# Stepwise LayerNorm statistics and five-piece output products in a two-layer transformer kernel on one core

## The chip, the core and the metric

One core of a Trainium2 chip runs the whole kernel. The metric is the device time of one execution in microseconds (us). The engines are PE (TensorE; its weight loads are PEld), DVE (VectorE), ACT (ScalarE), POOL (GpSimd) and the DMA queues that SP (SyncE) feeds. Each engine works through its own list of instructions in order and waits on semaphores for the others.

## What is computed

The input x has 4 batches of 1024 tokens of 256 channels, and a context has 77 rows of 192 channels for each batch. Two layers follow each other, each with a residual attention, a residual cross attention and a residual feed-forward part, and a LayerNorm stands ahead of each of the six:

```python
x = x + attn0(_layernorm(x));  x = x + cross0(_layernorm(x), ctx);  x = x + ffn0(_layernorm(x))
x = x + attn1(_layernorm(x));  x = x + cross1(_layernorm(x), ctx);  x = x + ffn1(_layernorm(x))
```

attn0 is a causal softmax attention with ALiBi, 16 heads of 16 channels. cross0 has 16 heads over 77 keys, ffn0 has ternary weights and activations cut to 8 bits. attn1 is a power attention (squared scores with gated decays), cross1 has 8 heads, and ffn1 rounds weights and activations to blockwise FP4. The LayerNorm has no weights: mean and variance of each token, then (x - mean) / sqrt(variance + 1e-5).

## The kernel before

**Tiles and streams.** A tile is 128 tokens, so a batch has NT = 8 tiles. X, all four batches, stays in SBUF. Two kinds of work are woven together: the attention of one batch (four groups of four heads, each in two halves of 512 queries), and the dense work of the batch before, which is cross attention and feed-forward, tile by tile through stages (`dense_steps`, `staged`). Dense stages of different tiles stand beside each other: `(6, 3)` runs stage 6 for the tile three behind.

**The planner.** `schedule` writes one list of steps, made once when the kernel is built. `merged` takes several streams of `(step, cost)`, each with a total and a stretch [begin, end] of the whole, and always emits the next step of the stream that has gone the least way. A step of cost 0 is followed at once by the next one of its stream. The costs are nanoseconds by their names and have no other effect than order. `walk` then goes through this one list for each engine and emits what that engine does for each step. So the list fixes the order on every engine, on the SP and POOL queues too, and an instruction that waits holds all later steps of its engine.

**PSUM.** Eight banks of 128 x 512 are handed out in the order of the list (`Places`): a step that fills a bank (`FILLS_A_BANK`) takes the next idle one, and `emptied_fill` says with which step it is free again. `x_out` and `f_down` take a bank with their first step and give it back with their last one.

**LayerNorm statistics.** `layer_norm_stats` (L1327 to L1353) runs on DVE as one burst: one BATCH_NORM_STATS2 for each tile (L1331), one BATCH_NORM_AGGREGATE for each (L1335), then twelve tiny operations on 128 x (number of tiles), each dependent on the one before and each with a wait for it (`after`, semaphore dve_own): add epsilon, two for the first guess of 1/sqrt, and three rounds of three (L1338, L1341, L1343, L1346, L1348, L1350). Four callers: `stats_a` ahead of an attention (8 tiles), `x_begin` through `x_stats` ahead of a cross attention (8 tiles, set "c"; in the last batch two halves of 4 tiles as a step of its own behind each half of the last group of heads), `b_begin` and `f_begin` ahead of a feed-forward (4 tiles at a time, 2 in the last batch, set "b"). All sets share the scratch ln_stats, ln_t and ln_v; each has means and 1/sqrt of its own. `normed` (L1357) uses them. In the list a burst is one step: `stats_a` has cost 0, `x_begin` has START_COST = 8000 ahead of the first tile of the dense stream, `b_begin` and `f_begin` have 300.

**Output products of the cross attention.** For a tile, `x_score` (PE L1187) gives the scores, `x_pT` (PE L918, ACT L2058) the transposed probabilities, and `x_out` (PE L1216) sums the products over the key pieces of 128: 16 x 77 keys are 10 pieces in layer 0, 8 x 77 are 5 in layer 1. Each piece is one matmul 128 x 256 in fp32, which the trace shows as two. A step has two pieces, so a tile has five steps (860 each by cost) or three (860, 860, 430), with steps of the attention between. With the last step DVE adds the bank to X (L1634). `f_down` is built the same way over the 6 pieces of the second FFN (L1293, DVE L1831).

**The last phase** merges three streams: the attention of the last batch over [0, 1], dense(1, 2) over [0, 1.05] and dense(1, 3) over [0.98, 1.7]. Dense(1, 3) uses memory of its own (xn_a, SQ, SK, xnT) and exponentials on ACT with sums (L2034).

Of the kernel before, what the change touches and what calls it, by code (L numbers as in the profile page):

```python
# [13 lines left out]
P = 128  # L14
# [189 lines left out]
def powers_steps(n):  # L204
    for half in range(2):
        yield ("v_decayed", n, half), 0
        for h in range(HG):
            yield ("diag_decay", n, half, h), 300
        before, last = None, half * TPB + 2
        for i, h in fills_of(half):  # L210
            yield ("power", n, half, i, h), 0
            if before:
                yield ("square", n, half, *before), 0
            before = (i, h)
            if h == (2 if i == last else HG - 1) and i >= 2:
                for kt in key_tiles(half, i - 2):
                    yield ("weigh", n, half, kt), 0
            yield ("pause",), 0.85 * HALF
        yield ("square", n, half, *before), 0
        for i in range(last - 1, last + 1):  # L220
            yield ("pause",), 400
            for kt in key_tiles(half, i):
                yield ("weigh", n, half, kt), 0
        yield ("out_both", n, half), 920
        yield ("near", n, half), 0
        yield ("far", n, half), 600
        if n == 2 * BATCH * NG - 1:
            yield ("x_stats", 1, n // NG % BATCH, half * TPB, (half + 1) * TPB), 0
# [32 lines left out]


def opening_steps():
    yield from merged((maxima_steps(0), MAXIMA, 0.40, 0.75), (values_steps(0, 0), VALUES, 0.0, 1.0))
    yield ("stats_a", 0, 1), 0
    yield from merged((exponentials_steps(0), EXPS, 0.0, 1.0), (maxima_steps(1), MAXIMA, 0.0, 0.85))


def second_layer_steps(b):
    n = (BATCH + b) * NG  # L270
    for g in range(NG):
# [6 lines left out]
        if g == 0 and b < BATCH - 1:  # L278
            yield ("stats_a", 1, b + 1), 0
# [57 lines left out]
def cross_pieces(l, b):  # L337
    nk = -(-XHEADS[l] * M // P)

    def pieces(t, stage):  # L340
# [46 lines left out]
def ffn1_pieces(b):  # L387
    nk = -(-FF1 // P)

    def pieces(t, stage):  # L390
# [20 lines left out]
        else:  # L411
            for k in range(0, nk, 2):
                yield ("f_down", b, t, k), 430 * min(2, nk - k)
# [3 lines left out]
def dense_steps(l, b):  # L417
# [20 lines left out]
    if not last:  # L438
        yield ("x_begin", l, b), START_COST
# [15 lines left out]
def schedule():  # L455
# [16 lines left out]
    order = [("stats_a", 0, 0)] + [step for step, _ in merged((front_steps(0, 0), FRONT0, 0.0, 1.0), (fold_steps(0, 0, 3), 3 * FOLD, 0.0, 1.0))]  # L472
    order += [("load", 0), ("load", 1)] + [step for step, _ in fold_steps(0, 3, 3)]
    for attention, cost_a, other, cost_b in phases:
# [3 lines left out]
                                         (dense_steps(1, BATCH - 1), cross1 + ffn1, 0.98, 1.7))]  # L478
    for t in (0, TPB):
        assert order.index(("x_stats", 1, BATCH - 1, t, t + TPB)) < order.index(("x_norm", 1, BATCH - 1, t))  # L480
# [14 lines left out]
def emptied_fill(step):  # L495
# [4 lines left out]
    if kind == "x_out":  # L500
        return (*step[:4], 0) if step[4] + 2 >= -(-XHEADS[step[1]] * M // P) else None
    if kind == "f_down":
        return (*step[:3], 0) if step[3] + 2 >= -(-FF1 // P) else None
# [97 lines left out]
def build(nc, x, ctxt, w, consts, out):  # L601
# [4 lines left out]
    with ExitStack() as ctx:  # L606
# [39 lines left out]
        ln_stats, ln_t, ln_v = sb("ln_stats", [P, NT, 6]), sb("ln_t", [P, NT]), sb("ln_v", [P, NT])  # L646
        stats_mem = {s: (ln_stats, sb(f"ln_mv_{s}", [P, NT, 2]), sb(f"ln_y_{s}", [P, NT]), ln_t, ln_v) for s in "abc"}
# [225 lines left out]
        def x_ready(engine, l, b):  # L873

            if l == 0:
# [37 lines left out]
        def tensor_program(e):  # L913
# [291 lines left out]
            def x_out(l, b, t, k0):  # L1205
# [7 lines left out]
                for k in range(k0, min(k0 + 2, nk)):  # L1213
# [3 lines left out]
                if k0 + 2 >= nk:  # L1217
# [67 lines left out]
            def f_down(b, t, k0):  # L1285
# [4 lines left out]
                for k in range(k0, min(k0 + 2, NK1)):  # L1290
# [3 lines left out]
                if k0 + 2 >= NK1:  # L1294
# [13 lines left out]
        def vector_program(e):  # L1308
            go = Waits(e)
            own, stats_end, part_done = [0], {}, {}  # L1310
# [16 lines left out]
            def layer_norm_stats(b, s, first=0, end=NT):  # L1327
                stats, mv, y, tmp, v = stats_mem[s]
                y, tmp, v = y[:, first:end], tmp[:, first:end], v[:, first:end]
                for t in range(first, end):  # L1330
                    st = e.bn_stats(stats[:, t, :], X[:, b, t, :])  # L1331
                note(st)
                after()
                for t in range(first, end):
                    ag = e.bn_aggr(mv[:, t, :], stats[:, t, :])  # L1335
                note(ag)
                after()
                note(e.tensor_scalar(v[:, :], mv[:, first:end, 1:2].rearrange("p t o -> p (t o)"), EPS_LN, None, ALU.add))  # L1338
                yi, vi = y[:, :].bitcast(I32), v[:, :].bitcast(I32)
                after()  # L1340
                note(e.tensor_scalar(yi, vi, 1, None, ALU.logical_shift_right))  # L1341
                after()
                note(e.tensor_scalar(yi, yi, -1.0, RSQRT_BITS, ALU.mult, ALU.add))  # L1343
                for _ in range(3):
                    after()
                    note(e.tensor_tensor(tmp[:, :], y[:, :], y[:, :], ALU.mult))  # L1346
                    after()
                    note(e.scalar_tensor_tensor(tmp[:, :], tmp[:, :], -0.5, v[:, :], ALU.mult, ALU.mult))  # L1348
                    after()
                    note(e.scalar_tensor_tensor(y[:, :], tmp[:, :], 1.5, y[:, :], ALU.add, ALU.mult))  # L1350
                for t in range(first, end):
                    stats_end[s, t] = own[0]
# [5 lines left out]

            def stats_a(l, b):
                x_ready(go, l, b)  # L1360
                layer_norm_stats(b, "a")
# [196 lines left out]
            def x_stats(l, b, first, end):  # L1558
                if l == 0:
                    go.wait_ge(*empty("proj", b, end - 2))  # L1560
                else:
                    go.wait_ge(x_powered, 2 * (b + 1) * NG - (2 - end // TPB))
                layer_norm_stats(b, "c", first, end)

            def x_begin(l, b):
                if not is_last(l, b):
                    x_stats(l, b, 0, NT)

# [13 lines left out]
            def x_norm(l, b, t):  # L1582
# [6 lines left out]
                normed(x_normed(l, b, t), b, "c", t).then_inc(xn_b_made, 1)  # L1589
# [38 lines left out]
            def x_out(l, b, t, k0):  # L1628
                if k0 + 2 < -(-XHEADS[l] * M // P):
# [5 lines left out]

            def b_begin(b, first, end):
                go.wait_ge(*empty("x_out", 0, b, end - 1, 0))
                layer_norm_stats(b, "b", first, end)
# [119 lines left out]
            def f_begin(b, first, end):  # L1758
                go.wait_ge(*empty("x_out", 1, b, end - 1, 0))
                layer_norm_stats(b, "b", first, end)  # L1760

# [64 lines left out]
            def f_down(b, t, k0):  # L1826
                if k0 + 2 < NK1:
# [6 lines left out]
            walk({"stats_a": stats_a, "norm_a": norm_a_, "cut": cut, "gate": gate, "gate_rows": gate_rows,  # L1834
                  "decays": decays_, "max": max_, "max_cut": max_cut_, "max_rows": max_rows_, "normalise": normalise,
                  "proj": proj, "power": power, "near": near_, "far": far_, "tern_sum": tern_sum,
                  "tern_scale": tern_scale_, "tern_cut": tern_cut, "x_stats": x_stats, "x_begin": x_begin,
                  "x_norm": x_norm,
                  "x_score": x_score, "x_scale": x_scale, "x_out": x_out, "b_begin": b_begin, "b_norm": b_norm,
                  "b_gate": b_gate, "b_up": b_up, "b_quant": b_quant, "b_down": b_down, "fp4w_load": fp4w_load,  # L1840
                  "fp4w_scale": fp4w_scale, "fp4w_round": fp4w_round, "f_begin": f_begin, "f_norm": f_norm,
# [412 lines left out]
        def sync_program(e):  # L2254
# [171 lines left out]
            def f_down(b, t, k0):  # L2426
                if k0 + 2 < NK1 or (t + 1) % TPB:
# [64 lines left out]
```

## Time and profile before

| | us |
|---|---|
| median of 3 runs | 2796.06 |
| lowest and highest of them | 2794.24, 2796.11 |
| the profiled execution | 2795.88 |
| its span, first to last instruction | 2794.6 |
| mean granted TensorE clock | 0.92 of 2.4 GHz |

The profile is of one execution. Its page gives the busy time of each engine, and the groups of instructions by line with the idle time ahead of them and what ended it. The chain that ended last is followed back from the last instruction; here it is followed back to 1738 us, so its shares add up to 37% of the span. A row of the timeline holds one instruction or a run of like ones, with "[idle before <-releaser]" where its engine stood idle.

### The profile page before, as it was taken

The page shows a single profiled execution, that of the slowest core. Times are in us where ns is not written, and L with a number is a line of the kernel's source. Part 1 is how long each engine was busy: PE and PEld are TensorE (multiplying, and loading weights), DVE is VectorE, ACT ScalarE, POOL GpSimd, SP SyncE. Part 2 cuts the span into 40 slices and gives each one's busy share as a digit, 9 for nine tenths or more (in the row PEclk, how much of TensorE's full clock was granted, in tenths as well). Part 3 has the DMA queues.
Part 4 walks back from the last instruction along what each step waited for, and adds up shares of the span by engine and source line. Part 5 has one row for each costly group of instructions (what it writes and reads, how often), then busy time and mean ns, then how long its engine had stood idle before and what let it go on. Part 6 is the DMA issues. An engine that isn't in the chain of part 4 may idle for free. (4 is left out here: it accounts for less than half of the span.)

```text
span 2794.6 us, 41968 instructions
## 1 busy us (share of the span) xinstructions
PE 2300.2 (82%) x15458; PEld 1357.9 (49%) x15518; DVE 1944.9 (70%) x4990; ACT 1405.2 (50%) x2817; POOL 668.2 (24%) x844
## 2 busy tenths in 40 slices
PE   7797789968899776788778967887988889879877
PEld 4343345535455333445345544554555455646555
DVE  2744767687477887576955669667766776678677
ACT  4355343434534433343546556754766476757531
POOL 0010002000022002220013322344543444435322
PEclk9898799989999888898899989998999989999999
DMA  6545221202502103311041121211221212311000
GB/s 182 117 109 127 53 69 36 56 24 56 136 23 62 34 15 74 92 30 41 9 87 25 46 49 25 66 36 47 57 53 31 51 27 55 55 30 34 9 1 15
DMA packets 102671, 149.62 MB, mean 54 GB/s; under 512 B 11962, under 2 KB 90146, under 8 KB 95842
## 3 DMA queue, kind: packets, MB, share of 16 engines
q1 hardware_dynamic: 102466, 146.94, 22.6%
q8 instruction: 123, 2.02, 0.3%
q14 instruction: 82, 0.67, 0.1%
HBM read 97.88 MB, written 49.02 MB: 53 GB/s over the span
## 5 line engine op out<-in xcount | busy, mean ns | idle before, releaser
L1916 ACT ACTIVATE prob<-bank 128x512 f32<-128x512 f32 x576 | 323.8, 602 | 337.3 <-PE bank L996 188.9
L1954 ACT ACTIVATE prob<-prob 128x512 f32<-128x512 f32 x576 | 342.5, 633 | 141.2 <-DVE prob L1499 140.3
L1445 DVE CUSTOM_DVE_ANT_0 bank<-bank,mask_qk 128x128 f32<-128x128 f32 (+3 forms) x512 | 244.1, 505 | 94.6 <-PE bank L979 93.4
L979 PE MATMUL bank<-SK,SQ 102*128 102x512 bf16 (+3 forms) x768 | 217.6, 356 | 82.2 <-DVE row_max L1445 19.7
L2186 POOL TENSOR_TENSOR prob<-prob,Y 128x256 f32<-128x256 f32 (+1 forms) x320 | 210.2, 668 | 313.2 <-ACT prob L1954 308.7
L1187 PE MATMUL bank<-arena 128*128 128x385 f32 (+2 forms) x576 | 223.6, 513 | 24.4 <-DMA arena<-A_dram 17.4
L996 PE MATMUL bank<-SQ,SK 105*128 105x512 bf16 (+3 forms) x768 | 225.7, 342 | 21.8 <-DVE row_max L1449 7.0
L1216 PE MATMUL bank<-arena 128*128 128x256 f32 (+2 forms) x880 | 238.4, 396 | 4.7 <-ACT arena L2058 4.7
L1499 DVE TENSOR_SCALAR prob<-bank 128x512 int32<-128x512 int32 x288 | 192.6, 681 | 49.0 <-PE bank L1066 47.6
L1066 PE MATMUL bank<-SQ,SK 96*128 96x512 bf16 (+3 forms) x768 | 189.5, 338 | 34.7 <-DVE prob L1499 18.0
L1272 PE MATMUL bank<-arena 128*128 128x352 f32 x512 | 188.1, 499 | 17.7 <-ACT arena L1851 14.8
L1851 ACT ACTIVATE arena<-bank 128x256 f32<-128x256 f32 (+5 forms) x252 | 128.1, 515 | 143.7 <-PE bank L1245 29.4
L2209 POOL TENSOR_TENSOR arena<-arena 128x704 f32<-128x704 f32 (+1 forms) x92 | 109.3, 1189 | 351.8 <-DVE arena L1715 193.0
L1216 PEld LDWEIGHTS bank<-arena 128*128 128x128 f32 (+2 forms) x880 | 163.3, 195 | 56.1 <-issue 21.9
L1949 ACT ACTIVATE prob<-bank 128x512 f32<-128x512 f32 x288 | 172.2, 598 | 27.6 <-PE bank L1066 27.4
L1449 DVE TENSOR_REDUCE row_max<-bank 128x1 f32<-128x512 f32 x256 | 175.5, 685 | 15.1 <-PE bank L979 14.9
L918 PE MATMUL bank<-ident,arena 128*128 128x128 f32 (+1 forms) x732 | 122.9, 295 | 65.4 <-POOL arena L2209 24.2
L1086 PE MATMUL bank<-prob,V_decayed 128*32 128x128 f32 x3584 | 155.2, 289 | 23.5 <-ACT prob L1954 18.7
L2203 POOL TENSOR_TENSOR arena<-arena 128x616 f32<-128x616 f32 (+1 forms) x56 | 80.8, 1443 | 380.7 <-DVE arena L1622 380.6
L979 PEld LDWEIGHTS bank<-SK,SQ 102*128 102x128 bf16 x768 | 72.4, 103 | 197.6 <-DVE row_max L1445 44.8
L1013 PE MATMUL bank<-prob,V 128*32 128x512 f32 (+3 forms) x1536 | 167.4, 535 | 0.8 <-DVE arena L1608 0.8
L1601 DVE TENSOR_REDUCE arena<-bank 128x6 f32<-128x462 f32 (+1 forms) x144 | 78.2, 543 | 120.8 <-PE bank L1187 120.8
(224 smaller groups left out, 4505.7 us busy)
## 6 DMA issues: line engine op xcount, KB each, us to landing
qk_dram<-qk_parts SPq DMA_DIRECT2D x128, 192.0 KB, 2.8
SQ<-qk_dram SPq DMA_DIRECT2D x32, 384.0 KB
SK<-qk_dram SPq DMA_DIRECT2D x32, 384.0 KB
SQ<-qk_dram SPq DMA_DIRECT2D x32, 256.0 KB
SK<-qk_dram SPq DMA_DIRECT2D x32, 256.0 KB
A_dram<-arena SPq DMA_DIRECT2D x48, 154.0 KB
VO_dram<-arena SPq DMA_DIRECT2D x48, 154.0 KB
arena<-A_dram SPq DMA_DIRECT2D x4, 1232.0 KB, 12.4
```

Of the source, the lines that this page charges most:

```text
L979: e.matmul(bank[:, 0:width], SQ[s][0:MAX_ROW, h, t * P:(t + 1) * P], SK[s][0:MAX_ROW, h, k0:k0 + width], start=True, stop=True).then_inc(r ...
L996: mm = e.matmul(bank[:, at:at + width], SK[s][0:L0_ROWS, head, kt * P:(kt + 1) * P], SQ[s][0:L0_ROWS, head, q0:q0 + width], start=True, st ...
L1066: mm = e.matmul(bank[:, at:at + width], SK[s][0:L1_ROWS, head, kt * P:(kt + 1) * P], SQ[s][0:L1_ROWS, head, q0:q0 + width], start=True, st ...
L1187: mm = e.matmul(bank[:, 0:n * M], xT[:, t % 2, c, :], A[:, c, h0 * M:(h0 + n) * M], start=c == 0, stop=c == CC - 1)
L1216: mm = e.matmul(bank[:, 0:C], pT[0:m, k, :], VO[0:m, k, :], start=k == 0, stop=k == nk - 1)
L1272: mm = e.matmul(bank[:, 0:HALF1], f_xT[:, t % 2, c, :], f_gu[:, c, c0:c0 + HALF1], start=c == 0, stop=c == CC - 1)
L1445: masked = e.tensor_tensor_reduce(bank[:, 0:width], bank[:, 0:width], mask_qk[:, HALF - width:HALF], 1.0, NEG, ALU.add, ALU.max, to)
L1449: e.reduce_max(to, bank[:, 0:width], AX.X).then_inc(vector_emptied, 1)
L1499: e.tensor_scalar(prob[number % NPROB][:, :].bitcast(I32), bank[:, :].bitcast(I32), 0x7FFFFFFF, None, ALU.bitwise_and).then_inc(vector_emp ...
L1916: e.activation(prob[number % NPROB][:, :], bank[:, :], ACT.Exp).then_inc(scalar_emptied, 1)
L1954: e.activation(pr, pr, ACT.Square, bias=EPS_POW / 2, scale=0.5).then_inc(squared, 1)
L2186: e.tensor_tensor(mine, mine, factors, ALU.mult).then_inc(diag_decayed, 1)
```

## The change

The burst becomes single steps `("ln", set, l, b, first, end, i)`: i counts one step for each tile's BATCH_NORM_STATS2, then one for all aggregates of the burst, then one for each of the twelve tiny operations. Every step notes its end, and the next step of the same set waits for that number. Sets "b" and "c" share a scratch, "a" has another, and the last batch's halves are a set "x" on the memory of "a". The wait for X moves into the first step.

Where the steps go: the seven later sets "a" are merged over the first half of a group of heads, at 350 each (the very first one stays in a row). Set "c" takes the place of the START_COST, 21 steps of 381. Set "b" emits its bn_stats and aggregates at once at 60 each; the twelve others are handed out two at a time (four in the last batch) ahead of each following stage. Set "x" has cost 0 and stays in a row.

`x_out` takes 5 pieces in a step (XG), so two steps a tile in layer 0 and one in layer 1. `f_down` keeps 2 (FG). The last dense stream is merged over [1.04, 1.76].

```diff
+XG, FG = 5, 2
+LN_CHAIN = 12
+def statistics_steps(s, l, b, first, end, cost):
+    for i in range(end - first + 1 + LN_CHAIN):
+        yield ("ln", s, l, b, first, end, i), cost
...
         if n == 2 * BATCH * NG - 1:
-            yield ("x_stats", 1, n // NG % BATCH, half * TPB, (half + 1) * TPB), 0
+            yield from statistics_steps("x", 1, n // NG % BATCH, half * TPB, (half + 1) * TPB, 0)
...
     if b + 1 < BATCH:
-        yield ("stats_a", *((0, b + 2) if b + 2 < BATCH else (1, 0))), 0
...
-                          (out_projection_steps(b), OUT, 0.10, 0.60))
+                          (out_projection_steps(b), OUT, 0.10, 0.60),
+                          (statistics_steps("a", *((0, b + 2) if b + 2 < BATCH else (1, 0)), 0, NT, 350), 21 * 350, 0.0,0.5))
...
-    yield ("stats_a", 0, 1), 0
-    yield from merged((exponentials_steps(0), EXPS, 0.0, 1.0), (maxima_steps(1), MAXIMA, 0.0, 0.85))
+    yield from merged((exponentials_steps(0), EXPS, 0.0, 1.0), (maxima_steps(1), MAXIMA, 0.0, 0.85),
+                      (statistics_steps("a", 0, 1, 0, NT, 350), 21 * 350, 0.0,0.5))
...
         if g == 0 and b < BATCH - 1:
-            yield ("stats_a", 1, b + 1), 0
+            beside.append((statistics_steps("a", 1, b + 1, 0, NT, 350), 21 * 350, 0.0,0.5))
...
-            for k in range(0, nk, 2):
-                yield ("x_out", l, b, t, k), 430 * min(2, nk - k)
+            for k in range(0, nk, XG):
+                yield ("x_out", l, b, t, k), 430 * min(XG, nk - k)
...
-    group = 2 if last else 4
+    group, waiting = 2 if last else 4, []

     def pieces(t, stage):
+        if waiting and stage < 18:
+            for _ in range(4 if last else 2):
+                if waiting:
+                    yield (waiting.pop(0)), 60
...
             if t % group == group - 1:
-                yield ("f_begin" if l else "b_begin", b, t + 1 - group, t + 1), 300
+                parts = [step for step, _ in statistics_steps("b", l, b, t + 1 - group, t + 1, 0)]
+                waiting.extend(parts[group + 1:])
+                for step in parts[:group + 1]:
+                    yield step, 60
...
     if not last:
-        yield ("x_begin", l, b), START_COST
+        yield ("x_begin", l, b), 0
+        yield from statistics_steps("c", l, b, 0, NT, START_COST / 21)
...
-                                         (dense_steps(1, BATCH - 1), cross1 + ffn1, 0.98, 1.7))]
+                                         (dense_steps(1, BATCH - 1), cross1 + ffn1, 1.04, 1.76))]
...
-        stats_mem = {s: (ln_stats, sb(f"ln_mv_{s}", [P, NT, 2]), sb(f"ln_y_{s}", [P, NT]), ln_t, ln_v) for s in "abc"}
+        scratch_a, scratch_bc = [(sb(f"ln_stats_{s}", [P, NT, 6]), sb(f"ln_t_{s}", [P, NT]), sb(f"ln_v_{s}", [P, NT]))
+                                 for s in ("a", "bc")]
...
+        stats_mem["x"] = stats_mem["a"]
...
+            def ln(s, l, b, first, end, i):
...
+                if i == 0:
+                    x_ready(go, s, l, b, end)
+                if i < tiles:
+                    op = e.bn_stats(stats[:, first + i, :], X[:, b, first + i, :])
+                else:
+                    go.wait_ge(dve_own, ln_done[s])
+                    if k == 0:
+                        for t in range(first, end):
+                            op = e.bn_aggr(mv[:, t, :], stats[:, t, :])
...
+                note(op)
+                ln_done[s] = own[0]
```

## Rows read from the trace of the kernel before

**Rows 1.** The page: span, busy times and shares, and the chain by engine.

```profile
span 2794.6 us, 41968 instructions
PE 2300.2 (82%) x15458; PEld 1357.9 (49%) x15518; DVE 1944.9 (70%) x4990; ACT 1405.2 (50%) x2817; POOL 668.2 (24%) x844
...
PE 13%; DVE 12%; ACT 7%; POOL 3%; issue 2%; DVEq 0%; POOLq 0%; ACTq 0%
```

**Rows 2.** Groups by line: one L1331 for each tile, three L1348 for each burst.

```profile
L1331 DVE BATCH_NORM_STATS2 ln_stats<-X 128x6 f32<-128x256 f32 x192 | 65.9, 410 | 0.0
...
L1348 DVE SCALAR_TENSOR_TENSOR ln_t<-ln_t,ln_v x105: 161/164/223, 12.1 to 2728.3; 128x4 f32<-128x4 f32 x48, 128x8 f32<-128x8 f32 x45, 128x2 f32<-128x2 f32 x12
```

**Rows 3.** Timeline of all engines, 1428 to 1452 us: two bursts in a row.

```profile
1432.57 2.71 DVE L1331 BATCH_NORM_STATS2 ln_stats<-X 128x6 f32<-128x256 f32 x8
...
1435.31 0.64 DVE L1335 BATCH_NORM_AGGREGATE ln_mv_a<-ln_stats 128x2 f32<-128x6 f32 x8
...
1438.18 0.17 DVE L1348 SCALAR_TENSOR_TENSOR ln_t<-ln_t,ln_v 128x8 f32<-128x8 f32 x1
1438.38 0.17 DVE L1350 SCALAR_TENSOR_TENSOR ln_y_a<-ln_t,ln_y_a 128x8 f32<-128x8 f32 x1
1438.47 2.70 DVE L1331 BATCH_NORM_STATS2 ln_stats<-X 128x6 f32<-128x256 f32 x8
...
1444.18 3.07 DVE L1499 TENSOR_SCALAR prob<-bank 128x512 int32<-128x512 int32 x5
1444.89 1.15 ACT L1954 ACTIVATE prob<-prob 128x512 f32<-128x512 f32 x2 [8.22 <-DVE prob L1499]
...
1444.92 0.61 PE L1066 MATMUL bank<-SQ,SK 96*128 96x256 bf16 x2 [8.45 <-DVE prob L1499]
```

**Rows 4.** Windows, 14 later 8-tile bursts plus 6 us: length, PE busy, clock, DMA share, GB/s.

```profile
380.10:391.90 11.80, 6.50 (x48) 0.86 1.01 189
...
746.70:758.50 11.80, 3.62 (x28) 0.72 1.01 193
...
1127.80:1139.60 11.80, 4.55 (x32) 0.77 1.02 226
...
sum 147.80, PE 94.19; mean PE 8.56
```

**Rows 5.** The same for the 14 bursts of 4 tiles of set "b".

```profile
575.20:585.40 10.20, 2.67 (x12) 0.79 0.11 42
...
sum 142.80, PE 98.67; mean PE 7.05
```

**Rows 6.** Timeline, 745 to 762 us: what PE waits for behind a burst "c".

```profile
753.14 1.12 PE L918 MATMUL bank<-ident,xn_b 128*128 128x128 f32 x4 [4.58 <-DVE xn_b L1357]
...
761.12 1.11 PE L1187 MATMUL bank<-arena 128*128 128x462 f32 x1 [6.22 <-DMA arena<-A_dram]
```

**Rows 7.** Timeline of PE, 400 to 430 us: output products, two pieces in a row.

```profile
420.10 1.03 PE L1216 MATMUL bank<-arena 128*128 128x256 f32 x4
420.96 0.60 PE L979 MATMUL bank<-SK,SQ 102*128 102x512 bf16 x2
```

**Rows 8.** Waits of DVE: waiting line, releaser, us in total, times, longest.

```profile
DVE X L1634 <- PE bank L1216: 91.7, 39, 7.5
```

**Rows 9.** Timeline of DVE, 2620 to 2680 us: end of the last attention.

```profile
2625.62 2.31 DVE L1357 TENSOR_SCALAR xn_a<-X,ln_mv_c,ln_y_c 128x256 f32<-128x256 f32 x3
...
2633.33 0.48 DVE L1601 TENSOR_REDUCE xnT<-bank 128x4 f32<-128x308 f32 x1 [3.41 <-PE bank L1187]
...
2638.43 0.20 DVE L1622 RECIPROCAL xnT<-xnT 128x8 f32<-128x8 f32 x1 [4.42 <-ACT xnT L2034]
...
2642.68 0.43 DVE L1530 TENSOR_TENSOR X<-X,norm_a 128x256 f32<-128x256 f32 x1
...
2643.61 1.40 DVE L1331 BATCH_NORM_STATS2 ln_stats<-X 128x6 f32<-128x256 f32 x4
...
2647.72 0.42 DVE L1634 TENSOR_TENSOR X<-X,bank 128x256 f32<-128x256 f32 x1
```

More of the change, by code:

```diff
@@ L411, in pieces @@
         else:
-            for k in range(0, nk, 2):
-                yield ("f_down", b, t, k), 430 * min(2, nk - k)
+            for k in range(0, nk, FG):
+                yield ("f_down", b, t, k), 430 * min(FG, nk - k)
     return pieces
@@ L471, in schedule @@
             phases.append((second_layer_steps(b), round1, dense_steps(1, b - 1), cross1 + ffn1))
-    order = [("stats_a", 0, 0)] + [step for step, _ in merged((front_steps(0, 0), FRONT0, 0.0, 1.0), (fold_steps(0, 0, 3), 3 * FOLD, 0.0, 1.0))]
+    order = [step for step, _ in statistics_steps("a", 0, 0, 0, NT, 0)] + [step for step, _ in merged((front_steps(0, 0), FRONT0, 0.0, 1.0), (fold_steps(0, 0, 3), 3 * FOLD, 0.0, 1.0))]
     order += [("load", 0), ("load", 1)] + [step for step, _ in fold_steps(0, 3, 3)]
@@ L500, in emptied_fill @@
     if kind == "x_out":
-        return (*step[:4], 0) if step[4] + 2 >= -(-XHEADS[step[1]] * M // P) else None
+        return (*step[:4], 0) if step[4] + XG >= -(-XHEADS[step[1]] * M // P) else None
     if kind == "f_down":
-        return (*step[:3], 0) if step[3] + 2 >= -(-FF1 // P) else None
+        return (*step[:3], 0) if step[3] + FG >= -(-FF1 // P) else None
     if kind == "x_exps":
@@ L645, in build @@
         tern_scale = sb("tern_scale", [P, 3])
-        ln_stats, ln_t, ln_v = sb("ln_stats", [P, NT, 6]), sb("ln_t", [P, NT]), sb("ln_v", [P, NT])
-        stats_mem = {s: (ln_stats, sb(f"ln_mv_{s}", [P, NT, 2]), sb(f"ln_y_{s}", [P, NT]), ln_t, ln_v) for s in "abc"}
+        scratch_a, scratch_bc = [(sb(f"ln_stats_{s}", [P, NT, 6]), sb(f"ln_t_{s}", [P, NT]), sb(f"ln_v_{s}", [P, NT]))
+                                 for s in ("a", "bc")]
+        stats_mem = {}
+        for s, (stats, tmp, v) in (("a", scratch_a), ("b", scratch_bc), ("c", scratch_bc)):
+            stats_mem[s] = stats, sb(f"ln_mv_{s}", [P, NT, 2]), sb(f"ln_y_{s}", [P, NT]), tmp, v
+        stats_mem["x"] = stats_mem["a"]
         xn_a = [sb(f"xn_a{i}", [P, 2, C]) for i in range(2)]
@@ L871, in cross_tile, with x_ready @@
             return (l * BATCH + b) * NT + t
-        def x_ready(engine, l, b):
-            if l == 0:
+        def x_ready(engine, s, l, b, end):
+            if s == "b":
+                engine.wait_ge(*empty("x_out", l, b, end - 1, 0))
+            elif s == "c" and l == 0:
+                engine.wait_ge(*empty("proj", b, end - 2))
+            elif s in ("c", "x"):
+                engine.wait_ge(x_powered, 2 * (b + 1) * NG - (2 - end // TPB))
+            elif l == 0:
                 engine.wait_ge(x_here[b], 16)
@@ L1212, in x_out @@
                     go.wait_ge(*free("x_out", l, b, t, 0))
-                for k in range(k0, min(k0 + 2, nk)):
+                for k in range(k0, min(k0 + XG, nk)):
                     go.wait_ge(*empty("x_pT", l, b, t, k // TPB * TPB))
@@ L1289, in f_down @@
                     go.wait_ge(*free("f_down", b, t, 0))
-                for k in range(k0, min(k0 + 2, NK1)):
+                for k in range(k0, min(k0 + FG, NK1)):
                     go.wait_ge(*empty("f_hT", b, t, k // TPB * TPB))
@@ L1309, in vector_program @@
             go = Waits(e)
-            own, stats_end, part_done = [0], {}, {}
+            own, stats_end, part_done, ln_done = [0], {}, {}, {}
             def after():
@@ L1325, in begin @@
                 e.tensor_copy(mask_kq[:, :, :], masks_f[:, 1:2, :].to_broadcast([P, TPB, P])).then_inc(masks_made, 1)
-            def layer_norm_stats(b, s, first=0, end=NT):
+            def ln(s, l, b, first, end, i):
                 stats, mv, y, tmp, v = stats_mem[s]
                 y, tmp, v = y[:, first:end], tmp[:, first:end], v[:, first:end]
[L1330 to L1338, printed above, removed]
-                yi, vi = y[:, :].bitcast(I32), v[:, :].bitcast(I32)
[L1340 to L1352, printed above, removed]
@@ new lines, in ln @@
+                yi, vi = y[:, :].bitcast(I32), v[:, :].bitcast(I32)
+                tiles, k = end - first, i - (end - first)
+                if i == 0:
[7 more added lines that the diff above has]
+                            op = e.bn_aggr(mv[:, t, :], stats[:, t, :])
+                    elif k == 1:
+                        op = e.tensor_scalar(v[:, :], mv[:, first:end, 1:2].rearrange("p t o -> p (t o)"), EPS_LN, None,
+                                             ALU.add)
+                    elif k == 2:
+                        op = e.tensor_scalar(yi, vi, 1, None, ALU.logical_shift_right)
+                    elif k == 3:
+                        op = e.tensor_scalar(yi, yi, -1.0, RSQRT_BITS, ALU.mult, ALU.add)
+                    elif k % 3 == 1:
+                        op = e.tensor_tensor(tmp[:, :], y[:, :], y[:, :], ALU.mult)
+                    elif k % 3 == 2:
+                        op = e.scalar_tensor_tensor(tmp[:, :], tmp[:, :], -0.5, v[:, :], ALU.mult, ALU.mult)
+                    else:
+                        op = e.scalar_tensor_tensor(y[:, :], tmp[:, :], 1.5, y[:, :], ALU.add, ALU.mult)
@@ L1354, in normed @@
+                note(op)
+                ln_done[s] = own[0]
+                if k == LN_CHAIN:
+                    for t in range(first, end):
+                        stats_end[s, t] = own[0]
             def normed(dst, b, s, t):
@@ L1556, in tern_cut @@
                 e.tensor_scalar(tern_bf, tern_tmp, -1.0, None, ALU.max).then_inc(tern_made, 1)
[L1558 to L1567, printed above, removed]
             def xn_b_free(number):
@@ L1634, in x_out @@
                 e.tensor_tensor(X[:, b, t, :], X[:, b, t, :], bank[:, 0:C], ALU.add).then_inc(vector_emptied, 1)
-            def b_begin(b, first, end):
-                go.wait_ge(*empty("x_out", 0, b, end - 1, 0))
-                layer_norm_stats(b, "b", first, end)
             def quantised(src, tmp, dst, si):
@@ L1756, in fp4w_round @@
                 fp4_rounding(w4_t1[:, at % 2, 0:width], w4_t2[:, 0:width]).then_inc(w4_rounded, 1)
-            def f_begin(b, first, end):
-                go.wait_ge(*empty("x_out", 1, b, end - 1, 0))
-                layer_norm_stats(b, "b", first, end)
             def f_norm(b, t):
```

25 lines of the change are left out of this document (11 added, 14 removed).

## The prediction

> **What bounds the kernel now.** I read the page first. PE is busy for 2300.2 of 2794.6 us (82%), DVE for 70%, ACT for 50% [rows 1]. No engine is full, so the time is made of PE's work and of the 494 us in which PE stands. The chain that ended last has DVE nearly as often as PE: 12 parts of 37 against 13 [rows 1]. So an instruction on DVE, wherever it stands, is on the path for about 12/37 = 0.32 of its time. Next I read the groups by line to count the bursts of LayerNorm statistics. There are 105 of L1348, three to a burst: 45/3 = 15 bursts of 8 tiles, 48/3 = 16 of 4 and 12/3 = 4 of 2, in all 35 [rows 2]. The timeline shows what a burst does to the others [rows 3]. Two bursts of 8 tiles fill DVE from 1432.57 to 1444.18. Behind them wait five L1499, each of which has to empty a bank. PE has filled the banks it has and then stands for 8.45 us, and ACT stands for 8.22 us. The reader should see that DVE isn't short of time here: the order of its list keeps the two others from their work.
>
> The windows tell how often that is so. Over the 14 later bursts of 8 tiles with 6 us behind each, PE works 94.19 of 147.80 us [rows 4]; at its mean of 0.823 it would work 121.6. It is short by 27.4. Over the 14 bursts of 4 tiles ahead of a feed-forward it works 98.67 of 142.80 us [rows 5] where 117.5 would be the mean: short by 18.9. That is 46.3 us of standing more than elsewhere.
>
> **Term 1, the stalls behind the bursts.** The change keeps every operation of a burst but lets attention and dense steps pass between them, so the banks are emptied on time. Not all of the 46.3 us comes back. In three windows, where a dense phase of layer 0 starts, PE waits for a DMA as well: at 761.12 the scores wait 6.22 us for A_dram, behind a wait of 4.58 us for the burst [rows 6]. The change moves neither that load nor the place of the first scores, and a PE that is not stopped earlier meets the same landing. These three windows work 6.50, 3.62 and 4.55 us where the mean gives 9.71 [rows 4], so 3.2 + 6.1 + 5.2 = 14.5 us stay. I count 46.3 - 14.5 = 31.8 us. The ends: 0, if DVE is late by as much at other places, and 46.3. It can't be below nothing by itself, as no operation is added and the first wait of each burst stands where X is ready anyway. I take the value near the upper half, because the 8.45 us in rows 3 need no more than one emptied bank in time.
>
> **Term 2, the chain of twelve.** In a burst the tiny operations start 0.20 us apart (1438.18, 1438.38), while the next one that depends on nothing starts 0.09 us behind the last one (1438.38, 1438.47) [rows 3]. Between other instructions a tiny operation should take the 0.09, 0.11 less. The seven sets "a" and seven sets "c" stand alone: 14 x 12 x 0.11 = 18.5 us of DVE time. Set "b" comes in pairs, so every second one still pays: 14 x 6 x 0.11 = 9.2. In the last batch they come in fours: 4 x 3 x 0.11 = 1.3. The opening burst and the two halves "x" stay in a row. The sum is 29 us of DVE time, worth 0.32 x 29 = 9.3 us on the path. The ends are 0 and 29.
>
> The Trainium skill, VectorE: DVE Perf Modes, section "The DRAIN you can't avoid", says that each operation waits until the pipe is empty, and that a semaphore behind every operation costs nothing extra. By it this term would be 0 and the time 2775, which is rival (b). The trace doesn't agree: eight aggregates without a wait between them take 0.64 us together, 0.08 or less each, and dependent ones with a wait take 0.20 [rows 3].
>
> **Term 3, five pieces in a step.** On PE nothing is won in speed: four matmuls (two pieces) span 1.03 us and the next line starts 0.86 us behind their start [rows 7], so a piece is 0.43 us whether in steps of two or of five. What moves is DVE's addition, L1634. It stands in the list right behind the last product step. That step lasted 2 x 0.43 = 0.86 us in layer 0 and 0.43 in layer 1; now it lasts 2.15 in both. Attention steps that DVE did in the meantime now stand behind the addition. So DVE comes earlier by 1.29 us in 32 tiles and by 1.72 in 24 (the last batch has nothing between): 41 + 41 = 82 us of new waiting at most. Today 39 of 64 additions wait, 91.7 us together [rows 8]. For the same share the new waiting is 39/64 x 82 = 50 us. Held up behind it are the maxima or the absolute values of the attention, which empty banks for PE and ACT. On the path this is between 0, since PE works through all of it, and 50. At DVE's share it would be 16; as PE, which is fuller, is at work meanwhile, I take about a third of that, 6 us lost. In layer 1 the fifth piece also needs the second transposed bank (ACT), but the last scores of the next tile stand between, so that costs nothing; without that cover it would be one copy a tile.
>
> **Term 4, the tail.** In the list before, the first steps of dense(1, 3) stand among the last of the attention. There DVE waits 3.41 and 4.42 us for its tile 0, and only then come the last lines of the attention (L1530 at 2642.68) and the second half's statistics [rows 9]. With the start at 1.04 the attention ends about 7.8 us earlier, near 2635, the statistics follow for 4.2 us, and the first normalisation stands near 2639.5, not 2625.6. Before, tile 0 took 2647.72 - 2625.62 = 22.1 us to its addition [rows 9]; the 4.2 us burst and some 3 us of attention lines fall out of that, so it takes some 15 and ends near 2654.5, 6 to 7 us later. The remaining tiles keep their pace. One or two us come back because tiles 4 to 7 no longer wait for the statistics. I take 5 us lost, between 0 and 14 (the whole shift).
>
> **Edits at no cost.** SP's and POOL's lists keep their order; no DMA moves past another, since `x_begin` stands where it stood. The statistics "a" start behind the value steps and end by the middle of a group; their user stands in the next group. "c" ends where the first normalisation stood, as its 21 steps of 381 add up to the old 8000. "b" ends some six stages after it begins, two rounds ahead of its user. Its extra 1440 of cost a dense phase is 1.1% of 125000 and shifts steps by a few us inside phases that have slack at their ends.
>
> **The sum.** Against the profiled execution, 2795.88 us (0.2 below the median of 2796.06): 2795.9 - 31.8 - 9.3 + 6 + 5 = 2765.8, so 2766.
>
> **The rivals.** (a) **All of it comes back.** Every stall goes, the DMA ones too, DVE's saving counts in full and nothing is lost: 2795.9 - 46.3 - 29 = 2720.6. For it: in rows 3 both PE and ACT stand through the burst, and the granted clock is 0.72 in the window at 746.7 against 0.92 over the run, so a PE that isn't stopped would also be faster. Against it: rows 6. (b) **The chain costs the same wherever it stands**, 0.20 a step, as if the wait were the operation's own: terms 1, 3 and 4 alone, 2795.9 - 31.8 + 11 = 2775. (c) **The stalls are moved.** The 65.9 us of L1331 [rows 2] stay DVE work, and after the burst at 575.2 DVE goes on with the normalisations of two tiles, so PE works only 2.67 of 10.2 us there [rows 5]. If what PE lacks is DVE's throughput and not the order, term 1 is nothing: 2795.9 - 9.3 + 11 = 2797.6. (d) **The wait at the cross addition takes the place of the bursts.** If the 50 us of new waiting at L1634 are all on the path and only half of terms 1 and 2 comes back: 2795.9 - 20.6 + 50 + 5 = 2830; with all of the gains 2810. Beside full gains it decides from (41.1 - 5) / 82 = 44% of the new waiting on the path. For it: it is already 91.7 us long, and 64 places have it where the bursts are 35. Against it: PE is at work all through it, and eight banks stand between.
>
> **How the numbers follow.** My forecast (terms near their values, 2750 to 2785) 0.47, (a) 0.15, (b) 0.10, (c) 0.10, (d) 0.18. About 0.2% (5.6 us) is what a measurement of this kernel can tell from no change. Faster: 0.47 + 0.15 + 0.10 = 0.72; the same 0.10; slower 0.18. The range reaches to (a) with 7 us more for the clock, 2714, and on the other side past (c) towards (d), 2806; what is left out is the far half of (d) and the worst of (a).
>
> **What would show each step.** Term 1: no row of the timeline with a PE idle of over 4 us behind DVE statistics, and PE's share above 82%. Term 2: L1346 to L1350 followed by other lines 0.09 us later. Term 3: the wait of L1634 for L1216 at 130 to 150 us, not 92. Term 4: first xn_a of the last batch behind the last L1530. Wrong it would be if PE's busy share stays at 82% though the bursts are gone (c), or if L1634's wait rises by more than PE's idle falls (d).

## The result and the profile after

The changed kernel takes 2836.65 us (median of 4 runs, 2829.92 to 2838.22), the kernel before 2796.09 in the same session. The ratio is 1.0143, 95% interval 1.0130 to 1.0156: slower by 41 us, where I had forecast 30 us less, and outside my range of 2714 to 2806.

The page of the changed kernel:

```profile
span 2836.9 us, 42014 instructions
...
PE 2328.2 (82%) x15518; PEld 1380.0 (49%) x15518; DVE 1951.9 (69%) x4990; ACT 1411.8 (50%) x2817; POOL 665.0 (23%) x844
```

PE takes the same 82% of a longer span, so it stands for more time than before: 508.7 us, not 494.4 [rows 1]. That understates it, as 60 records of matmuls are missing from the trace before (15458, not 15518). The control e5 below has the order of the kernel before and all the records: there PE stands for 483.3 us and is busy for 2312.6, at a granted clock of 0.916. After the change it stands for 25 us more and is busy for 16 us more, at 0.906. Yet the stall that I built on is gone. Where two bursts stood in a row [rows 3], DVE now does this (timeline of DVE, 1412 to 1450 us; L1363, L1368 and L1370 to L1381 are the statistics, L1529 was L1499):

```profile
1443.64 0.66 DVE L1529 TENSOR_SCALAR prob<-bank 128x512 int32<-128x512 int32 x1
1444.22 0.16 DVE L1370 TENSOR_SCALAR ln_v_bc<-ln_mv_c 128x8 f32<-128x8 f32 x1
1444.41 0.17 DVE L1373 TENSOR_SCALAR ln_y_c<-ln_v_bc 128x8 int32<-128x8 int32 x1
1444.49 0.42 DVE L1363 BATCH_NORM_STATS2 ln_stats_a<-X 128x6 f32<-128x256 f32 x1
...
1447.18 0.65 DVE L1379 SCALAR_TENSOR_TENSOR ln_t_bc<-ln_t_bc,ln_v_bc 128x8 f32<-128x8 f32 x1
1447.86 0.17 DVE L1381 SCALAR_TENSOR_TENSOR ln_y_c<-ln_t_bc,ln_y_c 128x8 f32<-128x8 f32 x1
1447.95 0.42 DVE L1363 BATCH_NORM_STATS2 ln_stats_a<-X 128x6 f32<-128x256 f32 x1
```

The reader should see two things. Banks are emptied (L1529) between the steps of the statistics. And a tiny operation is followed after 0.08 or 0.09 us when the next one doesn't depend on it (1444.41, 1447.86), after 0.19 when it does (1444.22). PE's waits for those lines, first in the kernel before, then after (line waited for, us, times, longest):

```profile
PE bank L1066 <- DVE prob L1499: 18.0, 5, 8.5
```

```profile
PE bank L1092 <- DVE prob L1529: 0.8, 4, 0.2
```

But at nearly the same place PE now stands for something else (timeline of all engines in the kernel after, 1436 to 1452 us):

```profile
1451.10 0.69 PE L944 MATMUL bank<-ident,xn_b 128*128 128x128 f32 x2 [8.37 <-DVE xn_b L1391]
```

Its list asks for the first transposition of the cross attention earlier in the attention than before, behind 8 power steps of the phase and not 10, and the normalisation isn't ready. PE's waits for the normalised tiles of the cross attention (xn_b), before, after, and in e10 below, which has the new order of the other steps but the old bursts:

```profile
PE bank L918 <- DVE xn_b L1357: 6.7, 2, 4.6
```

```profile
PE bank L944 <- DVE xn_b L1391: 26.1, 5, 8.4
```

```profile
PE bank L923 <- DVE xn_b L1362: 27.2, 4, 10.8
```

That is a first sign that the order of the other steps has moved.

**Where the time went, by phase.** The start of the first value copy of each batch (ACT, V<-bank), the start of the last addition of the last attention (X<-X,norm_a) and the end of the last addition of all are marks that both traces have, in us:

| kernel | V of (0,1) | (0,2) | (0,3) | (1,0) | (1,1) | (1,2) | (1,3) | last attention | end |
|---|---|---|---|---|---|---|---|---|---|
| before | 320.6 | 645.6 | 1045.2 | 1409.2 | 1768.8 | 2069.9 | 2372.3 | 2642.7 | 2791.6 |
| after | 317.2 | 636.0 | 1035.9 | 1413.0 | 1775.2 | 2087.7 | 2402.9 | 2673.8 | 2833.9 |

Up to 1040 us the change is 9 us ahead. The next phase gives back 13, the one behind it loses 3, the two full phases of layer 1 lose 11 and 13 more, and the stretch behind the last attention loses 11. One such phase, group by group of heads, in windows of the two kernels; the columns are stretch, length, busy us (instructions) of PE, PEld, DVE, ACT and POOL, granted clock, DMA share and GB/s. Before:

```profile
1768.80:1829.90 61.10, 52.15 (x503) 34.59 (x504) 43.48 (x125) 42.99 (x87) 24.57 (x39) 0.97 0.29 63
1829.90:1961.10 131.20, 102.70 (x665) 61.74 (x666) 95.30 (x218) 66.13 (x126) 51.95 (x66) 0.92 0.20 45
1961.10:2012.00 50.90, 48.55 (x477) 30.71 (x478) 40.95 (x80) 39.15 (x79) 27.94 (x37) 1.00 0.22 47
2012.00:2068.20 56.20, 52.17 (x496) 32.85 (x496) 34.22 (x62) 39.41 (x83) 25.27 (x30) 1.00 0.14 30
```

After:

```profile
1775.10:1843.10 68.00, 59.39 (x542) 41.41 (x541) 50.24 (x142) 46.56 (x94) 28.63 (x43) 0.95 0.26 57
1843.10:1978.00 134.90, 104.98 (x651) 61.47 (x650) 93.70 (x213) 64.15 (x121) 49.43 (x64) 0.87 0.20 45
1978.00:2031.20 53.20, 49.62 (x484) 30.96 (x482) 42.51 (x79) 39.64 (x82) 28.89 (x37) 1.00 0.18 37
2031.20:2087.10 55.90, 48.03 (x480) 30.19 (x478) 30.57 (x54) 39.11 (x79) 22.19 (x28) 1.00 0.23 52
```

The first group takes 6.9 us more and holds 39 more matmuls, the last one holds 16 fewer and takes the same time, with PE at 48.03 of 55.90 us where it had 52.17 of 56.20. The two groups between take 3.7 and 2.3 us more; the second holds 14 matmuls fewer, at a granted clock of 0.87 where it was 0.92. Dense work has moved from the end of the phase to its beginning. The statistics have not grown; the mixture has changed.

### The profile page after: what moved, and what is told of

The parts are those of the page before. It is cut to its first block and busy times, and to the rows that moved or that the text cites. A ratio compares the mean times of both kernels' runs of the same rounds, so it can differ in the third digit from the quotient of the medians.

```text
span 2836.9 us, 42014 instructions
## 1 busy us (share of the span) xinstructions
PE 2328.2 (82%) x15518; PEld 1380.0 (49%) x15518; DVE 1951.9 (69%) x4990; ACT 1411.8 (50%) x2817; POOL 665.0 (23%) x844
## 5 line engine op out<-in xcount | busy, mean ns | idle before, releaser
L1213 PE MATMUL bank<-arena 128*128 128x385 f32 (+2 forms) x576 | 233.9, 534 | 27.8 <-DMA arena<-A_dram 17.0
L1529 DVE TENSOR_SCALAR prob<-bank 128x512 int32<-128x512 int32 x288 | 193.6, 681 | 51.0 <-PE bank L1092 50.1
L1298 PE MATMUL bank<-arena 128*128 128x352 f32 x512 | 191.0, 506 | 31.5 <-ACT arena L1862 31.2
L1242 PE MATMUL bank<-arena 128*128 128x256 f32 (+2 forms) x880 | 212.5, 389 | 0.7 <-ACT arena L2069 0.4
L944 PE MATMUL bank<-ident,arena 128*128 128x128 f32 (+1 forms) x732 | 129.3, 303 | 79.1 <-DVE arena L1643 30.5
L1242 PEld LDWEIGHTS bank<-arena 128*128 128x128 f32 (+2 forms) x880 | 168.8, 195 | 40.8 <-issue 11.7
L1112 PE MATMUL bank<-prob,V_decayed 128*32 128x128 f32 x3584 | 149.4, 288 | 20.7 <-ACT prob L1965 19.4
L1039 PE MATMUL bank<-prob,V 128*32 128x512 f32 (+3 forms) x1536 | 161.6, 521 | 2.0 <-DVE arena L1694 1.1
L1213 PEld LDWEIGHTS bank<-arena 128*128 128x128 f32 x576 | 112.2, 209 | 95.0 <-issue 54.8
```

The source lines that it names most:

```text
L1213: mm = e.matmul(bank[:, 0:n * M], xT[:, t % 2, c, :], A[:, c, h0 * M:(h0 + n) * M], start=c == 0, stop=c == CC - 1)
L1242: mm = e.matmul(bank[:, 0:C], pT[0:m, k, :], VO[0:m, k, :], start=k == 0, stop=k == nk - 1)
L1298: mm = e.matmul(bank[:, 0:HALF1], f_xT[:, t % 2, c, :], f_gu[:, c, c0:c0 + HALF1], start=c == 0, stop=c == CC - 1)
L1529: e.tensor_scalar(prob[number % NPROB][:, :].bitcast(I32), bank[:, :].bitcast(I32), 0x7FFFFFFF, None, ALU.bitwise_and).then_inc(vector_emp ...
```

## The experiments

Ratios are to the kernel before on the same chip in the same session, with 95% intervals; three rounds each.

**The three parts.** e1 is the single steps alone, e2 the five pieces alone, e3 the tail alone, e4 the change with two pieces.

```diff
-XG, FG = 5, 2          # e1, e4
+XG, FG = 2, 2
-                         (dense_steps(1, BATCH - 1), cross1 + ffn1, 1.04, 1.76))]   # e1; e3 is this line the other way, in the kernel before
+                         (dense_steps(1, BATCH - 1), cross1 + ffn1, 0.98, 1.7))]
-            for k in range(0, nk, 2):      # e2, in the kernel before, with XG = 5 throughout x_out
+            for k in range(0, nk, XG):
```

e1: 

> The statistics as single steps alone; x_out keeps two pieces in a step and the last dense stream starts at 0.98. Theory P (the five-piece steps cost the time): about 2755 to 2770, faster than before by 1 to 1.5%. Theory S (the single steps themselves lose in the phases of layer 1, because a step delays the dense or attention steps behind it): 2810 to 2830. Theory T (the tail) would give what P gives, 2785 if the steps gain only the 9 us seen up to 1040 us.

e2: 

> The kernel before with five pieces in a step of x_out and nothing else. Theory P: 2830 to 2850, L1634's wait for the products up from 92 to 130 or more. Theory S: 2800 to 2805, my term 3 of 6 us. If the two effects work only together, both this and the steps alone are near 2796.

e3: 

> The kernel before with the last dense stream over 1.04 to 1.76 and nothing else. My term 4 says 5 us more, 2801, between 0 and 14 more. In the kernel after, the time from the last addition of the attention to the end is 163 us where it was 152, so theory T gives 11 us more, 2807.

e4: 

> The changed kernel with two pieces in a step again. Theory P: 2760 to 2780. Theory S: 2815 to 2835. If the parts add up, this is the steps alone plus the tail alone, within 5 us.

| kernel | median us | ratio | interval |
|---|---|---|---|
| e1 steps alone | 2818.42 | 1.0065 | 1.0042 to 1.0089 |
| e2 five pieces alone | 2804.65 | 1.0012 | 0.9997 to 1.0027 |
| e3 tail alone | 2800.49 | 1.0006 | 0.9994 to 1.0018 |
| e4 steps and tail | 2823.54 | 1.0088 | 1.0066 to 1.0110 |

The part that I had forecast at 41 us less costs 18 by itself. So theory S is met in its number, and P and T fall; whether the single steps themselves lose, as S says, is the question of the next runs. Five pieces and the tail cost little alone. In e2, DVE's wait for the products is up from 91.7 us, 39 times [rows 8], to this (waits of DVE):

```profile
DVE X L1635 <- PE bank L1217: 117.5, 54, 6.5
```

The additions do wait more, but 26 us of it make at most 7.6 us of time by the interval. In e3 the last attention ends at 2635.6 us, 7.1 earlier, and the tail behind it takes 159.8 us where it took 148.9: both as in my term 4, with a net below it.

**Steps or order.** By now I had a new theory, O. The 21 x 350 of set "a" don't only place its steps inside their group: `merged` passes every cost on, so the attention stream as a whole is charged 7350 more in a group (one of 22500 in layer 1). The outer merge then emits dense steps in its place. e9 keeps all steps (with two pieces and 0.98) but charges them nothing outside, which leaves every other step where it was: with the statistics taken out, its list is that of the kernel before. e10 is the opposite: the kernel before with its bursts, and the charge alone.

```diff
+def beside_statistics(*streams):                       # e9: for the merges that hold set a
+    for step, cost in merged(*streams):
+        yield step, 0 if step[0] == "ln" else cost
...
-                    yield (waiting.pop(0)), 60
+                    yield (waiting.pop(0)), 0
...
+def pauses():                                          # e10: one more stream in those merges, no steps
+    return [(("pause",), 350)] * 21, 21 * 350, 0.0, 0.5
```

e6 and e7 are the steps of set "a" and of set "b" alone with their costs, the other sets in rows at their old places.

e9: 

> All statistics as single steps, in the places that their costs give them inside their own group or stream, but with cost 0 towards the outer merge (the 300 of a group of tiles kept), so that all other steps stand in the order of the kernel before; two pieces, 0.98. Theory O (the time is lost because the 21 x 350 of set a are added to the attention stream and shift it against the dense stream): my terms 1 and 2 hold, 2755 to 2785. Theory I (the interleaving itself brings nothing or loses): 2795 to 2820, as with the steps alone (2818).

e10: 

> The kernel before, bursts and all, with 21 empty pauses of 350 merged where the change merges set a: nothing but the shift of the attention against the dense work, in the order that the changed kernel has. Theory O: slower, 2815 to 2840, as the shift costs its 20 us and the bursts are still there. Theory I: 2796 to 2803.

e6: 

> Only set a as spread steps, with its costs; b and c in rows at their old places; two pieces, 0.98. Theory O: 2810 to 2825, most of the loss of the steps alone. If the loss is from set b (pairs of steps ahead of each stage), near 2790.

e7: 

> Only set b as steps handed out in pairs, with its costs; a and c in rows at their old places; two pieces, 0.98. Theory O: 2785 to 2797, since b shifts the dense stream by 1440 a phase only. If set b is what loses: 2810 to 2820.

| kernel | median us | ratio | interval |
|---|---|---|---|
| e9 all steps, no charge | 2766.01 | 0.9876 | 0.9855 to 0.9897 |
| e10 charge of "a", no steps | 2841.97 | 1.0150 | 1.0131 to 1.0168 |
| e6 steps and charge of "a" | 2827.85 | 1.0103 | 1.0082 to 1.0124 |
| e7 steps and charge of "b" | 2822.52 | 1.0081 | 1.0064 to 1.0099 |

This is the clear pair of the study, and it answers theory S: the single steps don't lose. The steps gain 1.24%, 35 us, when nothing else moves, and 21 empty pauses, which issue no instruction, lose 1.5%. e10 and e6 have the same order of all other steps, so their difference, 0.47% or 13 us, is what the steps of "a" bring in that order. For "b", theory O had named 2785 to 2797, since its charge is only 1440; e7 measured 2822.5, so O had the size of that charge wrong, or its steps lose. The phase shown above, in e10:

```profile
1779.50:1850.10 70.60, 60.20 (x543) 41.14 (x542) 50.46 (x142) 46.33 (x94) 28.33 (x43) 0.93 0.26 55
...
2039.60:2099.20 59.60, 48.98 (x474) 30.15 (x474) 28.89 (x53) 38.99 (x79) 22.37 (x28) 0.94 0.22 48
```

and in e9:

```profile
1753.10:1810.70 57.60, 52.05 (x505) 33.88 (x503) 43.41 (x125) 43.22 (x87) 24.73 (x39) 1.00 0.31 67
...
1990.80:2047.00 56.20, 52.34 (x497) 32.86 (x496) 34.23 (x63) 39.43 (x83) 25.28 (x30) 1.00 0.15 31
```

e10 shows the mixture of the changed kernel with the bursts still in: a first group of 70.6 us and a last one in which PE has 48.98 of 59.60. e9 has the mixture of the kernel before, and its first group is 3.5 us shorter at a clock of 1.00, not 0.97. The lists of the two full phases of layer 1 say the same: in the kernel before the normalisation of the sixth tile stands behind 33 of the first group's 36 power steps, in e10 behind 16, and the last `f_down` behind all 144 of the phase, in e10 behind 133. So the last eleven run without dense work beside them.

**The charge of "b", set "c", and the whole change without charges.** e13 is the charge of "b" without its steps, e8 is "c" alone (its steps have the old 8000 together, so nothing else moves). e11 is e9 with five pieces, and e12 is e11 with 1.04 to 1.76: the whole change but for the charges.

```diff
-                waiting.extend(parts[group + 1:])      # e13, statistics in rows
+                waiting.extend([("pause",)] * LN_CHAIN)
```

e13: 

> The statistics in rows at their old places, and only the costs of set b as the change has them (12 x 60 handed out as empty pauses): all other steps stand in the order of set b alone (2822.5). Theory O: 2822 to 2840, the shift costs it and the steps of b bring up to 15 us back. If it was the pairs of steps ahead of each stage that lost: 2795 to 2803.

e8: 

> Only set c as single steps; a and b in rows at their old places; two pieces, 0.98. The steps have the 8000 of the old place together, so all other steps stand in the old order. Theory O: 2785 to 2797, a third of the 34 us that all steps without cost gained. It is above 2800 only if interleaving c costs something.

e11: 

> The steps with cost 0 towards the outer merge (2766) with five pieces in a step. If five pieces cost what they cost alone (3 to 5 us): 2768 to 2773. If they cost more beside single steps, as after against after with two pieces (13 us): 2777 to 2785, and the wait of L1653 for the products is well above that of the kernel without.

e12: 

> The whole change, five pieces and 1.04 to 1.76 included, with only the costs of the statistics towards the outer merge taken out. Theory O: 2768 to 2785, so that nothing but those costs makes the change slower than before. If the parts need each other to lose, above 2796.

| kernel | median us | ratio | interval |
|---|---|---|---|
| e13 charge of "b", no steps | 2825.70 | 1.0103 | 1.0088 to 1.0119 |
| e8 set "c" alone | 2794.00 | 0.9985 | 0.9972 to 0.9998 |
| e11 no charge, five pieces | 2763.63 | 0.9882 | 0.9865 to 0.9899 |
| e12 whole change, no charge | 2763.73 | 0.9879 | 0.9863 to 0.9896 |

With everything else as the change has it, e12 is 1.2% faster than before, and the change with its charges 1.4% slower. The charges cost 2.6%, 74 us, and they alone turn the sign. (With two pieces and 0.98 they cost 1.9%, e1 against e9.) The page and the wait at the addition of e12:

```profile
PE 2295.9 (83%) x15518; PEld 1355.1 (49%) x15518; DVE 1946.6 (70%) x4990; ACT 1408.0 (51%) x2817; POOL 667.3 (24%) x844
```

```profile
DVE X L1659 <- PE bank L1248: 109.9, 56, 5.6
```

That wait is 109.9 us in e12 and 101.6 in the slower kernel after, so it isn't what separates them. PE has the same 15518 matmuls in both. In e12 it stands for 466.4 us, 42 less than after the change, and it is busy for 32 us less, at a granted clock of 0.924 and not 0.906. So some 32 of the 74 us are the same products on a slower PE. Set "c" brings 4 us, less than a third of the 35. For "b", e13 and e7 have the same order of all other steps and differ by 0.2%, 6 us, with intervals that overlap: e13 shows that the charge of "b" loses, not its steps. The gains of the sets, 13, 6 and 4, add up to 23 of the 35 us; those of "a" and "b" were measured beside their charges only.

**How a charge costs.** Either the totals that the phases are merged with no longer fit, so one stream is through first, or any shift costs. e14 and e15 raise the totals under the two charges; e16 and e17 shift the dense work of the kernel before by 1440 a phase to either side. e15 is e13 with the totals raised.

```diff
-    round1 = FRONT1 + VALUES + NG * POWERS             # e14, e18; round0 and opening alike
+    round1 = FRONT1 + VALUES + NG * POWERS + 21 * 350
-    ... ffn0, ffn1 = ..., 47000, 94000                 # e15, e16, e18; e17 has 45560, 92560
+    ... ffn0, ffn1 = ..., 48440, 95440
```

e14: 

> The shift of set a alone (2842) with 7350 added to the attention totals of the phases that have it, so that attention and dense work end together again and only the first group of heads keeps more dense work beside it. Totals theory: 2796 to 2812. If the extra dense work beside the first group is what costs: 2825 to 2842. If any shift costs: above 2810.

e15: 

> The shift of set b alone (2826) with 1440 added to the dense totals. The dense steps then stand within one power step of where they stood before. Totals theory: 2794 to 2805. If the few steps that are still moved are enough: 2815 to 2826.

e16: 

> The kernel before with the dense totals 1440 higher and no cost added: dense steps come up to 1% of a phase earlier. Totals theory: 2790 to 2805. Any-shift theory: 2815 to 2830.

e17: 

> The kernel before with the dense totals 1440 lower and no cost added: dense steps come up to 1% of a phase later, as they do with the costs of set b. Totals theory and any-shift theory: both 2810 to 2830, as e13 (2826). If it is near 2796, the loss of e13 is from where exactly the 60s stand and not from the 1% as such.

| kernel | median us | ratio | interval |
|---|---|---|---|
| e14 charge of "a", totals raised | 2804.97 | 1.0028 | 1.0014 to 1.0041 |
| e15 charge of "b", totals raised | 2802.82 | 1.0018 | 1.0005 to 1.0031 |
| e16 dense 1% earlier | 2810.35 | 1.0049 | 1.0033 to 1.0065 |
| e17 dense 1% later | 2822.67 | 1.0083 | 1.0051 to 1.0116 |

Fitting totals take 1.2 of the 1.5% off "a" and 0.85 of the 1.03% off "b". That is the totals theory. But e16 and e17 add no cost at all and lose on both sides, against the totals theory for e16, whose 2810 lies between what the two theories named. Each of the orders tried near that of the kernel before is slower than it.

**Does that mend the change?** e18 is the whole change with the totals raised, e5 the statistics as single steps in rows, in the old order.

e18: 

> The whole change with the totals of its streams raised by what the steps add: 7350 for the attention phases with set a, 1440 for the dense streams. If totals are the main cause: the whole change without costs (2764) plus the 8 and 5 us that e14 and e15 kept, 2768 to 2785. If the crowding of the first group is worse beside single steps: 2796 to 2815.

e5: 

> Single steps with their notes, waits and separate scratch, but in rows at the old places, with the old order of everything, two pieces and 0.98: within 3 us of the kernel before. If notes and waits cost: 2802 to 2810.

e18 takes 2797.35 us, 0.9996 (0.9984 to 1.0008): 1.5% better than the change, but still 1.2% behind e12. So 41 of the 74 us are from totals that don't fit, and 33 from what fitting totals leave in place. That is more than the 8 and 5 us that e14 and e15 had left, and above the 2768 to 2785 that the totals theory named. What is left in the list is the crowded first group: the normalisation of the sixth tile stands behind 18 of its 36 power steps, in e12 behind 33. PE waits 31.5 us for xn_b in e18 and 11.7 in e12, which is 20 us. That these waits are the cause of the 33 is likely but was not tested. e5 is the control, 2797.19 us, 0.9995 (0.9981 to 1.0009): no cost of notes, waits and the second scratch is seen.

## Why the prediction was wrong

**The step that failed** is "Edits at no cost". It put the shift of the other steps at nothing. It looked at where the steps of each set begin and end, and at the 1440 of set "b", which it put down as a shift "by a few us inside phases that have slack at their ends". That charge alone costs 1.0% (e13). Of set "a" it didn't see the charge at all: 7350 in a group of 22500, which alone costs 1.5% (e10). Both together, with the steps, cost 2.6% (after against e12). It treated the planner's costs as a matter of where a new step lands, while they also set where all the others land. For the same reason "SP's and POOL's lists keep their order" was wrong: after the change 76 of the 381 places of SP's list and 748 of POOL's 1218 hold another step, and in both full phases of layer 1 dense steps come up to 17 power steps earlier. PE's waits for A_dram are unmoved by it (17.4 us before, 17.0 after). No rival had it. Rival (d) named a time of 2810 to 2830, near the measured one, for another reason, and e2 excludes that reason. The sign given for rival (c), PE's share staying at 82% with the bursts gone, came true, but (c) isn't the cause: e9 has the same work on DVE and gains. That sign couldn't tell a lack of DVE throughput from a worse order.

**Terms 1 and 2, together 41.1 us:** 35 us measured with the order kept (e9, interval 29 to 41). Term 1 is right as a mechanism. From e5 to e9, which differ in the bursts alone, all of PE's waits for the lines that empty prob's banks fall from 22.0 to 2.8 us, and PE stands for 24 us less in all. The three waits for A_dram stay, as told: 17.4 us before, 19.6 in e9. Term 2 is right in its spacing, 0.08 to 0.09 against 0.19 or 0.20 us, but its 29 us of DVE time aren't there: DVE is busy for 1946.2 us in e5 and 1945.7 in e9. Of the 420 tiny operations 48 last over 0.4 us in e9, 32 us together, where e5 has 5 of them with 4 us; the lines of the trace after show one such at 1447.18. So the 35 us are most likely term 1; a run that separates the two was not made. The rule of the Trainium skill weighed there (VectorE: DVE Perf Modes, "The DRAIN you can't avoid"), that each operation waits for the empty pipe, doesn't fit this spacing in the trace after either. The same section of the Trainium skill adds that a next operation which is not held starts earlier, and the 0.08 to 0.09 us agree with that.

**Term 3, 6 us lost:** alone 3 (e2), beside steps without charge 2 (e11 against e9, inside both intervals). The wait at the addition rose by 26 us alone and by 22 in e11, not by the 50 I had bounded it with, and in the changed kernel it is 101.6, where I had named 130 to 150. Beside the charges, five pieces go with a larger loss, 1.0143 against 1.0088 of e4 in another session; why was not tested.

**Term 4, 5 us lost:** 1.7 in e3, with an interval from 1.7 less to 5 more. The attention ended 7.1 us earlier (7.8 forecast) and the first normalisation came later, as told. The sum without the failed step, 2766, is within 3 us of e12, 2763.7. Part of that is luck: terms 1 and 2 gave 6 us less than the sum has, and terms 3 and 4 together cost nothing that e12 against e9 shows, where the sum has 11.

## What to carry to other kernels

Where one list of steps is made by merging streams by cost, a new step has two prices: its own instructions, and the shift that its cost gives to every step of the other streams. Check the second by comparing the lists with the new steps taken out, and when they differ, test the shift alone with empty steps. A burst of dependent statistics between steps that empty banks is worth splitting, here 1.2%, if the order of the rest is held.

## What I had not expected

A shift of dense work by 1440 of a phase's 125000 or 142000, in either direction and with the same instructions, costs 0.5 to 0.8% (e16, e17); e10 loses 1.5% with no instruction added.
